# Values in zero-padded planes, the head sum in PSUM, and a new order of the attention loop

### What is the reference?

```python
q = einsum('bld,hde->bhle', layernorm(x), W_Q); k, v = the same of ctx with W_K, W_V
q = xpos(q); k = xpos(k, downscale=True)
sim = einsum('bhnd,bhsd->bhns', q, k) * decay_mask        # causal, gamma**distance per head
ret = einsum('bhns,bhsd->bhnd', sim, v)
ret = (ret - ret.mean(-1)) / sqrt(ret.var(-1) + 1e-5)     # per head
gate = silu(layernorm(x) @ g_w.T + g_b)
x = x + ret * gate @ out_w.T + out_b
x = x + top1_expert(layernorm(x))                         # 8 experts, hidden 512
```

### Which lines change?

The values of a unit are copied into a buffer of zeros in four strips: strip s keeps the 8 columns of head s in each group of 32 and has zeros in the others. The products are four matmuls of 64 columns per group and block, which add into one PSUM region, so that one ACT copy per unit brings `retT`. The loop's order on PE is changed: the second half of a unit's products stands behind the next unit's scores. The root of the first normalisation is a power on POOL. Gate and output biases, loads, early constants, PSUM banks and the router's small products are placed anew.

```diff
+STRIPS = 4
+SW = GH * HD // STRIPS
-        values = [sb(f"values{r}", [P, 2, P]) for r in range(2)]
+        strips = [sb(f"strips{r}", [P, STRIPS * (UNIT + SW)]) for r in range(2)]
...
 # POOL
+            for r in range(2):
+                pool.memset(strips[r][:, :], 0.0).then_inc(strips_zeroed, 1)
+            def roots(c):
...
+                pool.tensor_tensor(rstd[:, tiles], var_eps[:, tiles], minus_half[:, :], ALU.pow).then_inc(rstd_done, 1)
...
-            pool.wait_ge(bias_in, 80)
-            for m in range(UNITS - 1):
-                if m >= 1:
-                    add_q(m + 1)
-                    multiply_k(m + 1)
-                    add_k(m + 1)
+            roots(0)
+            for m in range(UNITS - 2):
+                multiply_k(m + 2)
+                add_k(m + 2)
+                add_q(m + 2)
+                if m % 2 == 0:
+                    roots(m // 2 + 1)
                 if m == 0:
-                    for u in range(3):
-                        add_gate_bias(u)
-                if m < 4:
-                    add_out_bias(m)
+                    add_gate_bias(0)
+                add_gate_bias(m + 1)
                 if m in (3, 5):
                     square((m - 3) // 2)
-                if m + 3 < UNITS:
-                    add_gate_bias(m + 3)
+            add_gate_bias(UNITS - 1)
+            add_out_bias(2)
             square(2)
+            add_out_bias(3)
...
 # ACT
-                return nc.scalar.activation(values[m % 2][:, :, :],
-                                            bank[:, UNIT:2 * UNIT].rearrange("p (j f) -> p j f", j=2), ACT.Copy)
+                into = strips[m % 2][:, :].rearrange("k (s w) -> k s w", s=STRIPS)[:, :, 0:UNIT]
+                return nc.scalar.activation(
+                    into.rearrange("k s (r f) -> k s r f", f=Q)[:, :, :, 0:SW],
+                    bank_y[:, UNIT:2 * UNIT].rearrange("k (r s f) -> k s r f", s=STRIPS, f=SW), ACT.Copy
+                    ).then_inc(values_copied, 1)
...
-            def first_head(m):
+            def copy_ret(m):
                 act.wait_ge(av_done, 2 * m + 2)
-                if m >= 1:
-                    act.wait_ge(ret_done, m)
-                nc.scalar.activation(ret_sum[:, 0, :].rearrange("p (b n) -> p b n", b=2), product_banks[:, :, 0:P],
-                                     ACT.Copy, scale=head_mask[:, 0:1]).then_inc(head0_done, 1)
+                nc.scalar.activation(retT[:, m * UNIT:m * UNIT + UNIT].rearrange("p (b n) -> p b n", b=2),
+                                     product_banks[:, :, 0:P], ACT.Copy).then_inc(ret_done, 1)
...
 # DVE
-            def add_heads(m):
-                dve.wait_ge(head0_done, m + 1)
-                for g in range(1, GH):
-                    if g > 1:
-                        dve.wait_ge(head_added, 2 * m + g - 1)
-                    after = ret_sum[:, g, :] if g < GH - 1 else retT[:, m * UNIT:m * UNIT + UNIT]
-                    ins = nc.vector.scalar_tensor_tensor(
...
             for m in range(UNITS - 1):
-                if m >= 1:
-                    rotate_q(m + 1)
-                if m in (1, 2):
-                    invert_std(m + 1)
-                if m >= 1:
-                    add_heads(m - 1)
                 mask_scores(m, 0)
+                if m == 1:
+                    rotate_q(2)
                 mask_scores(m, 1)
-                if m in (0, 1):
-                    statistics(m + 2)
+                if m == 0:
+                    statistics(QT, 2 * QT)
+                if 1 <= m < UNITS - 2:
+                    rotate_q(m + 2)
+                if 1 <= m < 5:
+                    statistics(2 * QT + 2 * (m - 1), 2 * QT + 2 * m)
+            head_floor()
+            add_out_bias(0, 2)
+            add_out_bias(2, 4)
...
 # PE
-                for r in range(GROUPS):
-                    for b in range(2):
-                        keys = slice(SEQ * b, SEQ * b + SEQ)
-                        out_of = product_banks[Q * r:Q * r + Q, b, :].rearrange("p (g j i) -> p g j i", g=GH, j=2)[:, :, j, :]
-                        last = mm(out_of, values[m % 2][keys, j, Q * r:Q * r + Q], sim[j][keys, r, :],
-                                  start=True, stop=True)
+                heads = GH // STRIPS
+                for s in range(STRIPS):
+                    for r in range(GROUPS):
+                        for b in range(2):
+                            keys = slice(SEQ * b, SEQ * b + SEQ)
+                            at = UNIT * s + P * j + Q * r
+                            out_of = product_banks[Q * r:Q * r + Q, b, 0:heads * P].rearrange(
+                                "p (g j i) -> p g j i", g=heads, j=2)[:, :, j, :]
+                            last = mm(out_of, strips[m % 2][keys, at:at + Q],
+                                      sim[j][keys, r, heads * SEQ * s:heads * SEQ * s + heads * SEQ],
+                                      start=(s == 0), stop=(s == STRIPS - 1))
...
+            for m in range(UNITS):
+                scores(m)
...
+                    products(m - 1, 1)
+                if m + 3 < UNITS:
+                    project_qk(m + 3)
+                if m + 1 < UNITS:
+                    pe.wait_ge(gv_copied, m + 1)
+                    if m + 2 < UNITS:
+                        project_gate(m + 1, bank_y)
...
+                    project_values(m + 1, bank_y).then_inc(gv_done, 1)
...
+                products(m, 0)
```

More of the change, by code:

```diff
@@ L61 @@
 CONST_WIDTH = _at
+ROTARY_FROM = CONST_AT["rotary_k"][0]
+CENTRE_FROM = CONST_AT["centre"][0]
 EARLY_CONSTS = CONST_AT["head_mean"][0]
@@ L264, in _ @@
             load_xT(1)
+            sp.dma_start(wat[:, 4:7, :], w_attn[:, 4:7, :]).then_inc(late_w_in, 16)
             load_x(0)
+            load_xT(2)
             load_ctx(2)
-            load_xT(2)
-            sp.dma_start(wat[:, 4:7, :], w_attn[:, 4:7, :]).then_inc(late_w_in, 16)
             load_x(1)
+            load_xT(3)
+            load_ctx(3)
             load_x(2)
-            load_ctx(3)
-            load_xT(3)
+            load_xT(4)
+            load_ctx(4)
             load_x(3)
[L274 to L277, removed]
+            sp.dma_start(gate_bias[:, :], g_b.partition_broadcast(P)).then_inc(gate_bias_in, 16)
+            swap_pairs(2)
+            sp.dma_start(out_bias[:, :], out_b).then_inc(out_bias_in, 16)
             sp.dma_start(router_bias[:, :], b_gate.partition_broadcast(P)).then_inc(bias_in, 16)
@@ L284, in _ @@
             part = EXPERTS * HIDDEN // 4
-            for m in range(3, UNITS):
+            for m in range(4, UNITS):
                 swap_pairs(m)
[L287 to L290, removed]
+                cols = slice(part * (m - 4), part * (m - 3))
+                sp.dma_start(w1_all[:, cols], w1[:, cols]).then_inc(expert_w_in, 16)
+                sp.dma_start(w2_all[:, cols], w2[:, cols]).then_inc(expert_w_in, 16)
             sp.dma_start(b1_all[:, :], b1).then_inc(expert_w_in, 16)
@@ L331, in add_gate_bias @@
             def add_gate_bias(m):
-                pool.wait_ge(gv_copied, max(m - 1, 1))
+                if m == 0:
+                    pool.wait_ge(gate_bias_in, 16)
+                if m < UNITS - 1:
+                    pool.wait_ge(gv_copied, m + 1)
+                else:
+                    pool.wait_ge(last_gate_copied, 1)
                 pool.tensor_tensor(gate[:, 2 * m:2 * m + 2, :], gate[:, 2 * m:2 * m + 2, :],
                                    gate_bias[:, :].unsqueeze(1).broadcast_to([P, 2, D]), ALU.add).then_inc(gate_biased, 1)
+            def roots(c):
+                tiles = slice(QT * c, QT * c + QT)
+                pool.wait_ge(var_done, c + 1)
+                pool.tensor_scalar(var_eps[:, tiles], mean_var[:, tiles, 1], EPS, None, ALU.add).then_inc(var_eps_done, 1)
+                pool.wait_ge(var_eps_done, c + 1)
+                pool.wait_ge(halves_set, 1)
+                pool.tensor_tensor(rstd[:, tiles], var_eps[:, tiles], minus_half[:, :], ALU.pow).then_inc(rstd_done, 1)
             def add_out_bias(c):
                 pool.wait_ge(xT_in[c + 1], 16)
-                if c == 0:
-                    pool.wait_ge(xT_in[0], 16)
+                pool.wait_ge(out_bias_in, 16)
                 cols = slice(QUARTER * c, QUARTER * c + QUARTER)
-                pool.tensor_scalar(xT_plus_b[:, cols], xT[:, cols], out_bias[:, 0:1], None, ALU.add).then_inc(xb_done, 1)
+                pool.tensor_scalar(xT_plus_b[:, cols], xT[:, cols], out_bias[:, 0:1], None, ALU.add
+                                   ).then_inc(late_xb_done, 1)
             def square(g):
@@ L407, in _ @@
         def _(act):
-            act.dma_start(cst[:, 0:EARLY_CONSTS], consts[:, 0:EARLY_CONSTS]).then_inc(consts_in, 16)
+            act.dma_start(cst[:, 0:ROTARY_FROM], consts[:, 0:ROTARY_FROM]).then_inc(centre_in, 16)
+            act.dma_start(wat[:, 2:4, :], w_attn[:, 2:4, :]).then_inc(k_w_in, 16)
```

(216 more changed lines are left out.)

64 lines of the change are left out of this document (34 added, 30 removed).

### Where does the old version spend its time?

The page is one execution under the profiler, slowest core; times in us unless marked ns, Lnnn a source line. Parts: engine busy times, 40 slices in busy tenths (PEclk is TensorE's granted clock), DMA queues, the critical chain, the costliest instruction groups (busy, mean ns, idle before and its releaser), DMA issues.

```text
span 142.8 us, 3867 instructions
## 1 busy us (share of the span) xinstructions
PE 112.4 (79%) x1173; PEld 87.4 (61%) x1174; DVE 93.9 (66%) x281; ACT 72.5 (51%) x222; POOL 79.2 (55%) x93
## 2 busy tenths in 40 slices
PE   6989883996939598599970169789999999999820
PEld 2668561663604285388940033489999999999720
DVE  0198699759396796965998998256666665555310
ACT  4145936496994965316343500066555556666600
POOL 0062299999977483141099105778775555555550
PEclk9999999599986999779999655999999999999997
DMA  4999636288575300000028811343342111111110
GB/s 133 312 288 352 202 116 257 77 297 259 209 271 158 71 2 5 0 0 0 0 77 289 240 9 23 91 114 100 101 113 81 37 39 41 39 37 41 39 37 0
DMA packets 12883, 16.27 MB, mean 114 GB/s; under 512 B 3904, under 2 KB 9152, under 8 KB 12864
## 3 DMA queue, kind: packets, MB, share of 16 engines
q1 hardware_dynamic: 11440, 12.51, 27.6%
q0 software_dynamic: 1280, 3.22, 7.8%
q10 hardware_dynamic: 144, 0.30, 0.6%
HBM read 11.23 MB, written 3.22 MB: 101 GB/s over the span
## 4 chain that ended last, share of the span: by engine, by line
PE 40%; POOL 17%; DVE 17%; issue 10%; ACT 5%; DMA 4%; SPq 2%; DVEq 1%; ACTq 0%; POOLq 0%
PE product_banks L1150 14%; PE bank_y L1142 8%; PE score_banks L1142 7%; POOL k_parts L312 4%; DMA xT<-in_x_t 4%; POOL gate L333 4%; POOL xT_plus_b L341 2%; POOL q_sum L329 2%; DVE stats L703 2%; POOL squares L346 2%; PE product_banks L978 2%; POOL k_sum L323 2%; DVE in_lane L818 2%; ACT gate L438 1%; PE score_banks L1015 1%
## 5 line engine op out<-in xcount | busy, mean ns | idle before, releaser
L1150 PE MATMUL product_banks<-w_all,squares 128*128 x184 | 24.7, 277 | 0.7 <-ACT squares L569 0.7
L399 POOL DMA_INDIRECT out<-got_rows,indices x16 | 16.5, 1032 | 13.9 <-DVE got_rows L880 13.9
L569 ACT ACTIVATE squares<-bank_y,b_all 128x128 f32<-128x128 f32 x48 | 13.7, 368 | 20.7 <-PE bank_y L1142 20.7
L394 POOL DMA_INDIRECT got_rows<-token_rows,indices x16 | 16.4, 1026 | 12.7 <-DVE indices L830 8.1
L1150 PEld LDWEIGHTS product_banks<-w_all,squares 128*128 128x128 f32 x184 | 22.3, 191 | 0.9 <-issue 0.9
L423 ACT ACTIVATE q_heads<-q_sum,cst 128x256 f32<-128x256 f32 x32 | 14.4, 505 | 10.2 <-POOL q_sum L329 10.2
L639 DVE TENSOR_TENSOR sim<-score_banks,cst 128x1024 f32<-128x1024 f32 x16 | 18.7, 1213 | 0.0
L978 PE MATMUL product_banks<-sim,values 64*32 64x256 f32 x256 | 11.2, 431 | 8.8 <-DVE sim L639 8.5
L880 DVE SCALAR_TENSOR_TENSOR got_rows<-product_banks,got_rows 128x128 f32 x23 | 8.1, 351 | 15.0 <-PE product_banks L1150 15.0
L569 ACT ACTIVATE squares<-score_banks,b_all 128x128 f32<-128x128 f32 x44 | 12.5, 368 | 7.7 <-PE score_banks L1142 7.7
L909 PE MATMUL bank_y<-warm 128*128 128x512 bf16 x26 | 10.5, 572 | 4.1 <-DVE slot_parts L806 2.9
(11 more groups left out here) (156 smaller groups left out, 215.2 us busy)
## 6 DMA issues: line engine op xcount, KB each, us to landing
w_all<-in_w SPq DMA_DIRECT2D x8, 512.0 KB, 4.3
rows<-rows SPq DMA_DIRECT2D x12, 128.0 KB, 2.1
token_rows<-rows SPq DMA_DIRECT2D x3, 512.0 KB, 3.5
x_all<-in_x SPq DMA_DIRECT2D x4, 256.0 KB, 6.2
ctxT<-in_ctx SPq DMA_DIRECT2D x3, 256.0 KB, 6.9
xT<-in_x_t SPq DMA_DIRECT2D x3, 256.0 KB, 6.3
b_all<-in_b SPq DMA_DIRECT2D x1, 512.0 KB, 4.5
token_rows<-rows SPq DMA_DIRECT2D x2, 256.0 KB, 3.7
```

The costliest lines, as they stand in the source:

```text
L394: pool.indirect_dma_start(out=got_rows[:, t, :], out_offset=None, in_=token_rows[:, :], in_offset=bass.IndirectOffsetOnAxis(ap=indices[:, ...
L399: pool.indirect_dma_start(out=out[:, :], out_offset=bass.IndirectOffsetOnAxis(ap=indices[:, t:t + 1], axis=0), in_=got_rows[:, t, D:2 * D] ...
L569: last = nc.scalar.activation(hiddenT[r][:, c, :], h_bank[:, P * c:P * c + P], ACT.Silu, bias=b1_all[:, bass.ds((v & (EXPERTS - 1)) * HC + ...
L1150: last = mm(y_banks[r][:, 0:D], hiddenT[r][:, c, :], w2_all[:, bass.ds(experts[i] * (HC * D) + c * D, D)], start=(c == 0), stop=(c == HC - 1))
```

### How long did it take before?

| what | value |
|---|---|
| median of 3 runs | 145.0 us (144.71 to 145.06) |
| the profiled execution's own time | 144.63 us |
| its span | 142.8 us |
| PE busy | 112.4 us (79%) |
| VectorE (DVE) busy | 93.9 us (66%) |
| ScalarE (ACT) busy | 72.5 us (51%) |
| GpSimd (POOL) busy | 79.2 us (55%) |
| chain that ended last, by engine | PE 40%, POOL 17%, DVE 17%, issue 10% |

### What did the forecast say?

POOL set the pace of the attention loop before; PE was to become the bound at 5.7 us a unit. The sum was 145.0 - 3.5 (start) - 3 (end) + 1 (PE) = 139.5 us, range 134.5 to 145.0.

### Faster or slower?

Change in run time: +3.9%.

The changed kernel took 151.08 us, median of 4 runs (150.16 to 153.07), where the kernel before took 144.88 us (144.71 to 145.06). The ratio is 1.039, with a 95% interval of 1.034 to 1.045: slower. A ratio given with an interval compares only the runs within 1.5% of the fastest of their kernel; medians and ranges are of all runs. The profiled execution took 150.16 us, its span is 148.3 us.

A forecast was written before the change was run, and what follows sets the result against it.

The forecast's parts named there:

- bound the loop at 5.7 us a unit: Attention loop: PE becomes the bound at 2.05 + 1.05 + 2.6 = 5.7 us a unit, about 1 us longer over six units.
- 1.3 us for each half of a unit's products: PE, products: 64 records per half unit take 1.3 us, between 0.92 us and 1.84 us, where 0.69 us before.
- the relief of POOL and DVE: Attention loop: two output-bias quarters leave POOL, three additions per unit leave DVE; the DVE part buys little inside the loop.
- The start: Unit 2's query sum on POOL no longer stands behind four gate biases and a bias quarter; 3.5 us saved.
- the powers hidden: The four powers on POOL, without a profile row, were expected to be hidden.
- The end: Last two head sums leave the chain: three DVE additions of 0.50 us each, about 1.5 us twice, 3 us saved.
- The strongest way to slower: PE in the loop: issue of short matmuls costs 1.84 us a half; units of 6.78 us add 7.6 us, giving 146.1 us.

### Why was the prediction wrong?

The forecast was 139.5 us, between 134.5 and 145.0; the kernel took 151.08 us, 4% more than before. The main cause is the supply of instructions to PE. The change quarters the columns of every product matmul, which puts 766 more matmul records and as many weight loads on PE, and PE stopped for 0.3 to 1.5 us in the middle of groups, six times, 5.4 us together. Cutting the matmuls in four in the kernel before, with nothing else changed, brought four such stops of 4.5 us together and cost about 3.3 us (149.43 and 150.12 us in its two lowest runs, a median of 150.95 us over four, against 146.51 us). Issuing them wide again in the changed kernel, with its order kept and the head sum left out, took the stops away and brought it from 1.039 of the kernel before to 0.969. Both runs also change PE's own time for half a unit's products, 0.79 us in four and about 0.6 us wide, so the share of the stops is read from the traces: of the 6.0 us that the wide matmuls save over units 3 to 6, three stops are 3.85 us and the shorter halves 1.2 us.

The place of a stop is fixed in PE's program. Counted from the start, the stops lie ahead of matmul records 219, 598, 725, 977, 1104 and 1357 in the changed kernel, 220, 600, 726 and 1106 where only the matmuls were cut, and 599, 725, 851, 978 and 1358 with 32 matmuls put in at the start, which moved every stop found in both 31 or 32 records forward among the kernel's own matmuls. They are 126 or 127 records apart or a multiple of that. The instruction queue makes 16 loads of 16 KB in place of 10, and each of the 22 stops in the four traces that have them (the fourth moves the closing of the gate) ended 1.2 to 1.5 us after one of these loads had ended. A stop is thus a matter of the place in the program and of its supply, not of a bank or a semaphore.

Point by point:

- *PE was expected to bound the loop at 5.7 us a unit, with 1.3 us for each half of a unit's products.* PE did become the bound, but the price was too high and the wrong one. A half took 0.79 us, its loads hidden under its matmuls; with the products as wide matmuls and no stops PE went through a unit in 4.18 us. The failed step is that the instructions were priced only by how fast PE issues them and not by how fast they arrive. With the stops, units 3 to 6 took 18.7 us, as long as before (18.5 us), and the relief of POOL and DVE bought nothing.
- *The start was to give 3.5 us, by a shorter queue on POOL, with the powers hidden.* The scores of unit 2 began at 25.94 us, 0.7 us later than before. POOL did come to unit 2's query sum 1.5 us earlier (20.34 in place of 21.88 us), but then did a power of 1.04 us, which was not hidden, and the gate bias, and ACT, which takes its queue in order, waited 5.64 us for that bias with the query planes of unit 2 and the copy of unit 0 behind it. PE then idled for 3.07 us, and the granted clock was 0.50, the lower level of 1.2 GHz, from 26 to 32 us (before, from 25 to 28 us). The scores of unit 2 took 3.02 us, where they took 2.01 us before, at the lower level too; the 1.0 us on top fall on their second half, where matmul record 345 starts 1.2 us after an instruction load ended. With the gate closed later PE stopped ahead of this record for 1.34 us, so the supply is the likely reason here too; no run shows it alone. By the scores of unit 3 the kernel was 3.2 us behind. With the gate closed one unit later the wait was 0.73 us and the time 1.017 of before; part of the gain went into two new stops, 1.34 and 1.96 us, each of which again ended 1.3 to 1.4 us after a load.
- *The end was to give 3 us, two head sums off the chain.* From the scores of unit 7 to the third step that closes the attention on DVE (`attn`) it took 13.0 us, 12.4 before. The head sums are gone, but the chain there is now PE from 62.33 us to 72.72 us with one stop of 0.89 us in it, and the granted clock was 0.75 from 67 to 73 us, between its two levels. The wait for DVE was replaced by PE's own queue.
- *The strongest way to slower was 146.1 us, by short matmuls that cost 1.84 us a half.* The direction named PE and the short matmuls rightly, the mechanism was another. Nothing in the trace of the kernel before showed it: there PE takes fewer instructions per microsecond (152 matmuls from 30 to 40 us, 261 after) and has no such stop between 14 and 72 us.

The Trainium skill, "Runtime: NRT & Kernel Launch", section "Instruction fetch mechanics", describes the refill in 16 KiB blocks of 256 instructions; the trace agrees, with 0.26 MB in 16 loads and stops about 127 matmul and load pairs apart. The same section calls the cost of crossing a block mostly hidden; in the changed kernel it was 0.3 to 1.5 us at six places, so the measurement differs there and decides.

What stays open: what sets the start of a load, and what fills the 1.2 to 1.5 us between its end and the moment at which PE goes on. The load before the stop from 37.21 to 38.40 us ran from 36.1 to 37.1 us; in that stop itself only two loads of 8 KB on another instruction queue are on record, at 38.2 us, and in the other five stops there is none of these. That a slower stream of instructions hides the crossing is read from the traces; it was not tried with the rate alone changed.

### What carries over to other kernels?

Count the instructions of PE beside its columns: a split that keeps the columns and multiplies the matmuls and weight loads can cost more in the supply of the program than in the array, and idle time "issue" inside a group of like matmuls, at a steady count of records, is its sign, above all where each ends a like time after a load on the instruction queue. Where work moves between engines, read the in-order queue of the engine that carries it, and put what waits longest behind what others wait for. Take a term for the end of a stage only after asking which engine's queue ends last once the removed work is gone.

### What did the runs show of the hardware?

- PE ran 64 records of 64-column products in 0.79 us and the 64 weight loads under them in 0.70 us, 12 ns a record, with the tiles of four groups and two blocks side by side in the array. The Trainium skill, "TensorE: Matmul & The Clock Gate", section "Back-to-back issue gap", gives about 25 ns as the floor for 1 to 64 columns; this packed stream is below it.
- A power on POOL of 128 x 4 numbers took 1.04 us, as much as a square of 128 x 512 (1.04 us):

```profile
L370 POOL TENSOR_TENSOR squares<-retT 128x512 f32<-128x512 f32 x3 | 3.1, 1041 | 1.2 <-ACT retT L483 1.2
...
L358 POOL TENSOR_TENSOR rstd<-var_eps,minus_half 128x4 f32<-128x4 f32 x3 | 3.1, 1039 | 0.2
```
